# Causal attention: row tiles in the order 7, 6, 0, 1, 5, 4, 2, 3, the triangle added by VectorE, and the loop shifted by one step

**Profile.** How to read it: one execution, slowest core, us unless ns; L and a number is a source line. 1 busy time by engine, 2 the same in 40 slices (tenths; PEclk the granted TensorE clock), 3 DMA queues, 4 the chain that set the end, 5 groups by cost and what they waited for, 6 DMA issues and landing times. The chain is left out here.

```text
span 2041.7 us, 39187 instructions
## 1 busy us (share of the span) xinstructions
PE 1727.6 (85%) x11178; PEld 1421.0 (70%) x11179; DVE 1325.4 (65%) x2911; ACT 1030.0 (50%) x2290; POOL 836.5 (41%) x909
## 2 busy tenths in 40 slices
PE   6789989989988729885399999999999999648883
PEld 3456656656655628774388899999899988648772
DVE  4588888888888563333567776776677677563334
ACT  4877686787674425552244333433344333235551
POOL 0577877877877237774100100010010000057772
PEclk8779789789785859998699999999999999659997
DMA  2344434434434131113000000000000000101115
GB/s 79 99 121 132 133 115 138 129 114 149 125 120 155 52 140 49 49 49 93 15 1 0 0 0 0 0 0 0 0 0 0 0 0 0 42 16 50 48 47 138
DMA packets 88913, 122.45 MB, mean 60 GB/s; under 512 B 12186, under 2 KB 45406, under 8 KB 88320
## 3 DMA queue, kind: packets, MB, share of 16 engines
q1 hardware_dynamic: 78752, 102.14, 16.5%
q0 software_dynamic: 9216, 17.85, 3.3%
q10 hardware_dynamic: 864, 1.51, 0.2%
HBM read 106.24 MB, written 16.25 MB: 60 GB/s over the span
## 5 line engine op out<-in xcount | busy, mean ns | idle before, releaser
L2093 ACT ACTIVATE attn_probs<-attn_ps_s,attn_neg_max 128x128 f32<-128x128 f32 (+7 forms) x258 | 190.6, 739 | 369.4 <-DVE attn_neg_max L2131 283.6
L535 POOL TENSOR_TENSOR taps_in<-mac_state,mac_c_all 128x512 f32<-128x512 f32 x256 | 325.7, 1275 | 80.7 <-DVE mac_state L999 64.6
L2016 PE MATMUL attn_ps_o<-attn_v,attn_pT 128*128 x2304 | 303.5, 277 | 2.2 <-issue 1.2
L2016 PEld LDWEIGHTS attn_ps_o<-attn_v,attn_pT 128*128 128x128 f32 x2304 | 277.6, 192 | 7.8 <-issue 5.7
L1990 PE MATMUL attn_ps_s<-attn_xk,attn_y 128*128 (+1 forms) x1158 | 268.0, 359 | 1.1 <-ACT attn_probs L2093 1.1
L2131 DVE TENSOR_REDUCE attn_neg_max<-attn_ps_s 128x1 f32<-128x128 f32 (+7 forms) x258 | 194.2, 753 | 75.1 <-PE attn_ps_s L1992 73.0
L1940 POOL CAST attn_m<-attn_m_all 128x256 fp32r (+1 forms) x33 | 13.2, 400 | 547.8 <-PE attn_ps_p L1960 545.5
L1761 ACT ACTIVATE experts_hT<-experts_ps_h,experts_b 128x128 f32<-128x128 f32 x576 | 164.2, 368 | 103.9 <-PE experts_ps_h L1728 103.9
L1990 PEld LDWEIGHTS attn_ps_s<-attn_xk,attn_y 128*128 128x128 f32 x1158 | 195.6, 191 | 26.3 <-issue 1.3
L2168 DVE COPY attn_pT<-attn_ps_t 128x512 f32<-128x512 f32 (+3 forms) x384 | 198.5, 545 | 2.6
L1224 PE MATMUL mac_bank<-ident,taps_in 128*128 128x128 f32 x1024 | 191.3, 326 | 8.5 <-POOL taps_in L535 8.3
(11 more groups left out here) (266 smaller groups left out, 3067.1 us busy)
## 6 DMA issues: line engine op xcount, KB each, us to landing
mac_c_all<-c_rows SPq DMA_DIRECT2D x256, 256.0 KB, 3.3
mac_b_all<-c_rows SPq DMA_DIRECT2D x40, 256.0 KB, 3.7
combine_rows<-expert_rows SPq DMA_DIRECT2D x32, 256.0 KB, 5.1
w<-in_w SPq DMA_DIRECT2D x2, 2048.0 KB, 10.2
experts_xs<-token_rows,source POOLq DMA_INDIRECT x144, 2.5
expert_rows<-experts_ys,target POOLq DMA_INDIRECT x144, 2.3
x<-in_hidden SPq DMA_DIRECT2D x8, 256.0 KB, 5.8
token_rows<-mac_stage SPq DMA_DIRECT2D x8, 256.0 KB, 3.9
```

Source lines behind the costliest of these rows:

```text
L535: pool.tensor_tensor(read[:, i % READS, :], state[:, i % STATES, :], c_all[:, i % CSLOTS, :], ALU.mult)\
L2016: last = pe.matmul(ps_o[:, 0:D], pT[:, s % 2, j * P:(j + 1) * P], v[:, G % 2, j, (s // TB) * D:(s // TB + 1) * D], start=(j == 0), stop=(j ...
L2093: act.activation(probs[:, s % 2, 0:n], ps_s[:, s % 2, 0:n], ACT.Exp, bias=neg_max[:, s % 2:s % 2 + 1], accum_out=row_sum[:, s % 4:s % 4 + ...
```

**Old kernel.**

| what | value |
|---|---|
| time, median of 3 runs | 2043.18 us |
| the profiled execution's own time | 2043.49 us |
| its span | 2041.7 us |
| TensorE matmuls busy (PE) | 1727.6 us, 85% |
| VectorE busy (DVE) | 1325.4 us, 65% |
| ScalarE busy (ACT) | 1030.0 us, 50% |
| GpSimd busy (POOL) | 836.5 us, 41% |
| scores matmuls, line 1990 | x1158, 268.0 us |
| triangle matmuls, line 1992 | x258 |
| maxima on VectorE, line 2131 | x258, 194.2 us |
| exponentials on ScalarE, line 2093 | x258, 190.6 us |
| first to last scores matmul | 1021.5 to 1739.5 us |

**Computes.**

```python
qkv = jnp.einsum('bnc,fc->bnf', xn, w_qkv).reshape(b, n, 3, HEADS, DIM_HEAD)   # 8 heads of 128
q, k, v = (qkv[:, :, 0], qkv[:, :, 1], qkv[:, :, 2])
q = q * DIM_HEAD ** (-0.5)
sim = jnp.einsum('bihd,bjhd->bhij', q, k)
causal_mask = jnp.triu(jnp.ones((n, n), dtype=bool), k=1)
sim = jnp.where(causal_mask, neg, sim)
attn = jax.nn.softmax(sim, axis=-1)
out = jnp.einsum('bhij,bjhd->bihd', attn, v).reshape(b, n, DIM_INNER)
return jnp.einsum('bnf,cf->bnc', out, w_out)
```

**Patch.** Steps no longer take the row tiles in the order 0 to 7 but in the order 7, 6, 0, 1, 5, 4, 2, 3. The matmul with the bf16 identity goes; VectorE adds an f32 triangle to the diagonal tile in PSUM ahead of the maximum, with a semaphore between the two. The scores of row tile 4 start 128 columns into their buffer, so that they split into 384 and 256 columns, where they were 512 and 256 (128 of these unused). The first step's work is done ahead of the loop, and the loop runs from step 1 to step 16, so that the values of step 15 stand behind the scores and the turn of the next pair's step 0.

```diff
--- before.py
+++ after.py
@@ -1855,8 +1855,9 @@
     at = sorted(projections)
     before = {s: at[n - 1] for n, s in enumerate(at)}
     V_CHUNKS = 4
-
-    parts = [[(lo, min(lo + 4, s % TB + 1)) for lo in range(0, s % TB + 1, 4)] for s in range(STEPS)]
+    ROW = (7, 6, 0, 1, 5, 4, 2, 3)
+
+    parts = [[(lo, min(lo + 4, ROW[s % TB] + 1)) for lo in range(0, ROW[s % TB] + 1, 4)] for s in range(STEPS)]
     upto = [sum(len(p) for p in parts[:s + 1]) for s in range(STEPS)]
     UNITS = upto[-1]
     PASSES = ((0, 0), (0, 1), (1, 0))
@@ -1873,8 +1874,7 @@
         neg_max = s_.sb("neg_max", [P, 2])
         row_sum = s_.sb("row_sum", [P, 4])
         inv_sum = s_.sb("inv_sum", [P, 2])
-        ident16 = s_.sb("ident16", [P, P], BF16)
-        causal = s_.sb("causal", [P, P], BF16)
+        causal = s_.sb("causal", [P, P])
         ps_s = s_.ps("ps_s", [P, 2, L])
         ps_t = s_.ps("ps_t", [P, 2, CH])
         ps_p = s_.ps("ps_p", [P, CH])
@@ -1903,18 +1904,17 @@
         added = s_.sem("added")
         block = s_.block()
 
+        def offset(i):
+            return P if i == CH // P else 0
+
         def sequence(G):
 
             return 0 if isinstance(G, int) else (G // PAIRS) % B
 
         @block.gpsimd
         def _(pool):
-            pool.memset(ident16[:, :], 0.0).then_inc(mask_steps, 1)
             pool.memset(causal[:, :], 0.0).then_inc(mask_steps, 1)
-            pool.wait_ge(mask_steps, 2)
-            pool.affine_select(out=ident16[:, :], in_=ident16[:, :], compare_op=ALU.not_equal, fill=1.0,
-                               base=0, pattern=[[-1, P]], channel_multiplier=1).then_inc(mask_steps, 1)
-
+            pool.wait_ge(mask_steps, 1)
             pool.affine_select(out=causal[:, :], in_=causal[:, :], compare_op=ALU.is_ge, fill=-1e30,
                                base=0, pattern=[[-1, P]], channel_multiplier=1).then_inc(mask_steps, 1)
 
@@ -1975,22 +1975,23 @@
 
             def scores(G, s, head, slot):
 
-                i = s % TB
+                i = ROW[s % TB]
                 t = G * STEPS + s
 
                 pe.wait_ge(y_lo, 2 * head + i // 4 + 1)
                 pe.wait_ge(probs_ready, t + 1)
                 b = sequence(G)
                 n = (i + 1) * P
-                for lo in range(0, n, CH):
-
-                    hi = min(lo + CH, n)
-                    wide = max(hi, lo + 2 * P)
+                o = offset(i)
+                for lo in range(0, o + n, CH):
+
+                    hi = min(lo + CH, o + n)
+                    first = max(lo, o)
+                    wide = max(hi, first + 2 * P)
                     for k, (one, two) in enumerate(PASSES):
-                        pe.matmul(ps_s[:, i % 2, lo:wide], y[:, slot, one, i * P:(i + 1) * P],
-                                  xk[:, b % 2, two, lo:wide], start=(k == 0), stop=(hi < n and k == 2))
-                pe.matmul(ps_s[:, i % 2, i * P:n], ident16[:, :], causal[:, :], start=False, stop=True)\
-                    .then_inc(scores_ready, 1)
+                        last = pe.matmul(ps_s[:, s % 2, first:wide], y[:, slot, one, i * P:(i + 1) * P],
+                                         xk[:, b % 2, two, first - o:wide - o], start=(k == 0), stop=(k == 2))
+                last.then_inc(scores_ready, 1)
 
             def turn(G, s):
 
@@ -2046,16 +2046,16 @@
 
                     pe.wait_ge(v_copied, c)
                 project_v(0, c)
-            for s in range(2):
+            for s in range(3):
                 scores(0, s, 0, 0)
+            turn(0, 0)
             with pe.Fori(0, B * PAIRS) as G:
-                for s in range(STEPS):
+                for s in range(1, STEPS + 1):
 
                     r = s + 2
                     scores(G + r // STEPS, r % STEPS, 2 * G + r // TB, (r // TB) % 2)
-                    turn(G, s)
-                    if s > 0:
-                        values(G, s - 1)
+                    turn(G + s // STEPS, s % STEPS)
+                    values(G, s - 1)
                     if s in projections:
                         kind, ahead, c = projections[s]
 
@@ -2068,7 +2068,6 @@
                             project_y(G + ahead // 2, c, 2 * G + ahead, ahead % 2)
                         else:
                             project_v(G + 1, c)
-                values(G, STEPS - 1)
 
         @block.scalar
         def _(act):
@@ -2086,11 +2085,12 @@
 
             def exponentials(G, s):
                 t = G * STEPS + s
-                i = s % TB
+                i = ROW[s % TB]
 
                 act.wait_ge(max_ready, t + 1)
                 n = (i + 1) * P
-                act.activation(probs[:, s % 2, 0:n], ps_s[:, s % 2, 0:n], ACT.Exp, bias=neg_max[:, s % 2:s % 2 + 1],
+                o = offset(i)
+                act.activation(probs[:, s % 2, 0:n], ps_s[:, s % 2, o:o + n], ACT.Exp, bias=neg_max[:, s % 2:s % 2 + 1],
                                accum_out=row_sum[:, s % 4:s % 4 + 1]).then_inc(probs_ready, 1)
 
 
@@ -2105,10 +2105,12 @@
                 take_v(0, c)
             for s in range(2):
                 exponentials(0, s)
+            act.wait_ge(turned, upto[0])
+            exponentials(0, 2)
             with act.Fori(0, B * PAIRS) as G:
-                for s in range(STEPS):
-
-                    act.wait_ge(turned, UNITS * G + upto[s])
+                for s in range(1, STEPS + 1):
+
+                    act.wait_ge(turned, UNITS * (G + s // STEPS) + upto[s % STEPS])
                     exponentials(G + (s + 2) // STEPS, (s + 2) % STEPS)
                     if s in projections:
                         kind, ahead, c = projections[s]
@@ -2127,8 +2129,14 @@
 
             def maxima(G, s):
 
-                dve.wait_ge(scores_ready, G * STEPS + s + 1)
-                dve.tensor_reduce(neg_max[:, s % 2:s % 2 + 1], ps_s[:, s % 2, 0:(s % TB + 1) * P], AX.X, ALU.max,
+                t = G * STEPS + s
+                i = ROW[s % TB]
+                o = offset(i)
+                diagonal = ps_s[:, s % 2, o + i * P:o + (i + 1) * P]
+                dve.wait_ge(scores_ready, t + 1)
+                dve.tensor_tensor(diagonal, diagonal, causal[:, :], ALU.add).then_inc(masked, 1)
+                dve.wait_ge(masked, t + 1)
+                dve.tensor_reduce(neg_max[:, s % 2:s % 2 + 1], ps_s[:, s % 2, o:o + (i + 1) * P], AX.X, ALU.max,
                                   negate=True).then_inc(max_ready, 1)
 
             def add(G, s):
@@ -2136,7 +2144,7 @@
 
                 dve.wait_ge(inv_ready, t + 1)
                 dve.wait_ge(pv_ready, t + 3)
-                x = g.x[:, (G // PAIRS) * TB + s % TB, :]
+                x = g.x[:, (G // PAIRS) * TB + ROW[s % TB], :]
                 dve.scalar_tensor_tensor(out=x, in0=ps_o[:, 0:D], scalar=inv_sum[:, s % 2:s % 2 + 1], in1=x,
                                          op0=ALU.mult, op1=ALU.add).then_inc(added, 1)
 
@@ -2150,29 +2158,32 @@
                                          op0=ALU.mult, op1=ALU.subtract).then_inc(fold_lo, 1)
             for c in range(2):
                 rest_of_y(c, 0, 0)
-            for s in range(2):
+            dve.wait_ge(mask_steps, 2)
+            def take_turned(G, s):
+                t = G * STEPS + s
+
+                dve.wait_ge(probs_ready, t + 3)
+                dve.wait_ge(added, t + 1)
+                dve.reciprocal(inv_sum[:, s % 2:s % 2 + 1], row_sum[:, s % 4:s % 4 + 1]).then_inc(inv_ready, 1)
+                for n, (lo, hi) in enumerate(parts[s]):
+                    u = upto[s] - len(parts[s]) + n
+
+                    dve.wait_ge(turned, UNITS * G + u + 1)
+                    dve.wait_ge(pv_ready, t + 1)
+                    dve.tensor_copy(pT[:, s % 2, lo * P:hi * P], ps_t[:, u % 2, 0:(hi - lo) * P])\
+                        .then_inc(pT_copied, 1)
+
+            for s in range(3):
                 maxima(0, s)
+            take_turned(0, 0)
             with dve.Fori(0, B * PAIRS) as G:
-                for s in range(STEPS):
-                    t = G * STEPS + s
+                for s in range(1, STEPS + 1):
                     maxima(G + (s + 2) // STEPS, (s + 2) % STEPS)
-
-                    dve.wait_ge(probs_ready, t + 3)
-                    dve.wait_ge(added, t + 1)
-                    dve.reciprocal(inv_sum[:, s % 2:s % 2 + 1], row_sum[:, s % 4:s % 4 + 1]).then_inc(inv_ready, 1)
-                    for n, (lo, hi) in enumerate(parts[s]):
-                        u = upto[s] - len(parts[s]) + n
-
-                        dve.wait_ge(turned, UNITS * G + u + 1)
-                        dve.wait_ge(pv_ready, t + 1)
-                        dve.tensor_copy(pT[:, s % 2, lo * P:hi * P], ps_t[:, u % 2, 0:(hi - lo) * P])\
-                            .then_inc(pT_copied, 1)
-                    if s > 0:
-                        add(G, s - 1)
+                    take_turned(G + s // STEPS, s % STEPS)
+                    add(G, s - 1)
                     if s in projections and projections[s][0] == "y":
```

(3 more changed lines are left out.)

**Outcome.** Slower: a run takes 1.1% more time than it did.

The changed kernel takes 2063.58 us (median, 2059.84 to 2066.54), the kernel before 2042.1 us in the same comparison: 1.0106 times as long, 95% interval 1.0094 to 1.0119. The profiled execution of the changed kernel has a span of 2059.0 us, that of before 2041.7 us. From the first matmul of the attention stage to the first matmul of the next stage it is 994.17 to 1763.19, 769.0 us; before it was 997.74 to 1746.22, 748.5 us. So the stage itself is 20.5 us longer. (The spans differ by less, 17.3 us, because what lies ahead of the stage was 3.6 us shorter in that execution.)

What follows compares the result with a forecast made beforehand. The prediction took TensorE to bound the attention stage: 2043 us, less 20 for triangle and tile 4, plus 42 for TensorE's wait in step 3, gives 2065. It took 2064 us, range 2034 to 2078.

Steps and rivals of the forecast that it cites:

- TensorE bounds the stage: Attention stage: TensorE sets the time, busy 99.71 of 100 us; what leaves its stream is gained, what makes it wait lost.
- the new order makes TensorE wait for that copy in step 3: Step 3 of each head: buffer free after 4.5 us, TensorE there after 3.2; waits 1.3 us in 32 heads, 42 us.
- the chain: Step 3, from the projection's start: maximum, exponential, ScalarE's copy of y, VectorE's rest, in order; about 3.0 us, 4.5 with what follows.
- The gain of 20 us from triangle and tile 4: TensorE's scores: 256 triangle matmuls of 0.06 us gone, 15 us; tile 4 at 640 columns, not 768, 5 us.
- the sum: Whole kernel: 2043 us less 20 gained plus 42 of waiting is 2065; 2064 was taken.
- The loop's end hides nothing: End of the attention loop: TensorE does not idle there, so no gain was counted.
- the other steps come out just in time: Steps of a head other than step 3: no further wait of TensorE was counted.

**Why the prediction was right, and where it was off.**

The prediction was 2064 us, slower; measured were 2063.58 us, against 2042.1.

The main cause of the slowdown is a wait of TensorE once in each of the 32 heads, 1.47 us of its stream each, 47 us together. In step 3 of a head TensorE projects the second half of the next head's y. VectorE must write the rest of that y (its low part), and stands in order behind ScalarE's copy of it; only after that does it copy the turned probabilities whose buffer TensorE needs. The new order puts small tiles there, so TensorE arrives early. With nothing changed but the place of that one write in VectorE's stream, one step later, the kernel took 2013.59 us and the stage was 47.2 us shorter. Of the 1.47 us in each head some 0.8 are VectorE's idle time ahead of the write, and 0.7 the write itself.

- That TensorE bounds the stage, so that what leaves its stream is gained and what makes it wait is lost: right. It was busy for 99.71 of 100 us before, for 93.12 in the changed kernel, and with the wait removed for 100.00.
- That the new order makes TensorE wait for that copy in step 3: right, and a little too small. The wait was forecast at 1.3 us per head, 42 us, from durations of the kernel before; it measured 1.47, 47 us. The triangle took 0.29 us and 0.33 with its wait, as estimated (0.3). By the Trainium skill, page "VectorE: DVE Perf Modes", section "The TRN2 errata", an fp32 tensor_tensor add takes (N + 151) / 0.96 ns; for 128 columns that gives an estimate of 291 ns, and the trace agrees: 285 to 300 ns. From the projection's start TensorE had the buffer after 4.64 us (1400.97 to 1405.61), where 4.5 had been added up. Without the wait it would have been there after 3.17 us, where 3.2 had been added up. The rest of the difference is rounding.
- That the chain runs through VectorE's order and not through its load: right. VectorE idled for 0.79 us in the middle of it, and in the kernel with the write moved it was busier (82.72 against 78.04 of 100 us) while the view of waits lists no wait of TensorE in the loop. The Trainium skill, page "TensorE: Matmul & The Clock Gate", section "Architectural detail: the array is 16× 32×32, not 1× 128×128", calls VectorE's and ScalarE's queues strict FIFO; the trace agrees, as no copy went ahead of the waiting write.
- The gain of 20 us from triangle and tile 4: right in sum, wrong in its parts. By start distances the scores with their triangle take 0.65 us less per head, 21 us. In the old order, where only the triangle and the split differ, each tile gives 0.06 to 0.08 and tile 4 0.22 (1.11 to 0.89), as forecast (0.06 and 0.22). In the new order tiles 5 and 7 give 0.16 and 0.15, tile 4 0.14 and tiles 3 and 6 next to nothing. So the order itself moves the scores' cost of tiles 4 to 7 by 0.07 to 0.09 either way, which the sum did not foresee, and which cancels over a head; at tile 3 the turn behind the scores still waits some 0.06 us for VectorE's copy.
- "The loop's end hides nothing, as TensorE does not idle there" failed. In the kernel before the view of waits lists only 1.2 us, 7 waits of 0.17 us, but the shifted loop alone, put into the kernel before, took 2035.43 us against 2041.22, and the stage was 7.7 us shorter. In the new order the shift is worth more still: without it the changed kernel took 2089.74 us, 26 us more, because the values of the last step now wait for an add that stands behind a large maximum (1.09 us, where it was 0.42), and the next turn for a copy.
- Not in the sum at all: the scores ahead of the stage's end, for a pair that doesn't exist, are now of tiles 7, 6 and 0 with the turn of tile 7, 1.40 + 1.31 + 0.36 + 0.88 = 3.95 us, where they were of tiles 0 and 1, 0.92 us: 3 us.
- That the other steps come out just in time: right, as the wait named is the only one that the view of waits lists in the loop.

So that the time was met within 1 us was luck: misses cancelled. Forecast were -20 for the scores, nothing for the shift and +42 for the wait; the runs show -21 for the scores, -8 for the shift, +47 for the wait and +3 at the end, +21 in sum, against 21.5 measured by the medians and 20.5 in the stage.

Most of the loss comes with the order. With the old order and all else of the change the kernel took 2038.4 us, so the order costs 25 us. There triangle and split give nothing: beside the kernel before with the loop shifted the stage is 2.4 us longer, because another wait, of 19.2 us in 30 heads (0.64 and 0.95 us of the stream in turn, some 25 us in 32), eats the 22 us that TensorE saves. With the triangle back on TensorE in the new order the kernel took 2057.95 us, 5.6 us less than the changed one: the wait shrank from 1.38 to 0.54 us, but the matmuls came back.

What stays open is what makes the wait in the old order. It is there only with the triangle on VectorE and tile 4 split. The timeline puts it also behind the rest of y of steps 1 and 9, which is argued and not shown: the run that moved a rest of y in that order moved the one of steps 3 and 11 (2036.69 us), and the wait stayed as it was.

**What to carry to other kernels.**

Before an order of steps is changed, follow the in-order stream of each helping engine through the lightest steps: it is an instruction that must wait for a third engine, with something urgent behind it, that starves the bounding engine, and moving that one instruction can be worth more than the order (47 us of the stage here, against 25). Busy shares do not tell: here VectorE was the cause at 78% and harmless at 83%. For an engine that looks fully busy, compare the start distances of the same work in two rounds of a loop; the view of waits missed up to 0.3 us at one place here.

**What the runs showed of the hardware that was not expected.**

- The same scores matmuls take TensorE's stream 0.07 to 0.09 us more behind the values of a step than behind a projection. From their first start to the turn's, tile 4 takes 0.89 us behind a projection (old order) and 0.97 behind values (new order), tile 6 1.22 and 1.30, and the other way round tile 5 1.14 behind values (old order) and 1.05 behind a projection (new order), tile 7 1.46 and 1.39. Tiles 0 and 1, which both run three passes of 256 columns, take 0.36 behind a projection and 0.44 behind values in either order. All of these are at a granted clock of 1.00, and the view lists no wait at them. What makes it was not tried.
- At the start of the loop's body TensorE's stream lost 0.28 us in one round and 0.33 in the next (0.51 and 0.56 against 0.23 us between the same two starts), of which the view of waits lists 0.17 us in every other round, under "issue". Nothing that these values wait for was late: VectorE's copy had ended 0.38 us earlier, its add 1.38 and ScalarE's copy of v 2.95. What takes the time is open.
